# Language-model tower: expert products issued by tile form, memory products alternated between row halves, rest chunks first, new step orders

**Profiler page.** How to read it: one execution, slowest core, us unless ns; L and a number is a source line. 1 busy time by engine, 2 the same in 40 slices (tenths; PEclk the granted TensorE clock), 3 DMA queues, 4 the chain that set the end, 5 groups by cost and what they waited for, 6 DMA issues and landing times.

```text
span 1605.9 us, 27216 instructions
## 1 busy us (share of the span) xinstructions
PE 1414.9 (88%) x8658; PEld 659.0 (41%) x8720; DVE 1121.5 (70%) x2380; ACT 810.9 (50%) x1227; POOL 668.2 (42%) x1245
## 2 busy tenths in 40 slices
PE   0556777999999999999999999999999999999988
PEld 0233353434444444534444444435344444433322
DVE  2326657777777777787777777877777777857454
ACT  0332526465564738374655638283745647363532
POOL 4457374626354453536364444535263424321000
PEclk9756878999999999999999999999999999999989
DMA  4002020202020020302020200202020201111000
GB/s 116 7 7 51 2 51 2 52 9 52 3 52 7 26 31 8 51 8 51 8 48 4 49 8 15 43 8 51 8 51 1 51 2 32 21 30 25 7 7 7
DMA packets 39910, 42.61 MB, mean 27 GB/s; under 512 B 23040, under 2 KB 33664, under 8 KB 38272
## 3 DMA queue, kind: packets, MB, share of 16 engines
q1 hardware_dynamic: 35760, 37.71, 10.2%
q0 software_dynamic: 4096, 4.20, 3.3%
HBM read 27.87 MB, written 14.02 MB: 26 GB/s over the span
## 4 chain that ended last, share of the span: by engine, by line
PE 67%; ACT 13%; DVE 7%; issue 7%; POOL 3%; DMA 1%; SPq 1%; ACTq 0%; DVEq 0%; POOLq 0%
PE psum L408 61%; PE psum L414 4%; ACT pr L766 3%; ACT L800 2%; DVE nm L1015 2%; ACT sl L800 1%; ACT L687 1%; PE psum L492 1%; ACT L692 1%; ACT ab L692 1%; DVE hh L1140 1%; DMA ks<-kscr 1%; DVE hc L977 1%; ACT stT L714 1%; DVE mt L971 1%
## 5 line engine op out<-in xcount | busy, mean ns | idle before, releaser
L800 ACT ACTIVATE sl<-psum 128x1024 f32<-128x1024 f32 x192 | 196.1, 1021 | 282.4 <-PE psum L408 282.1
L1140 DVE TENSOR_TENSOR hh<-psum,sl 128x1024 f32<-128x1024 f32 x192 | 234.2, 1220 | 82.2 <-PE psum L408 52.4
L1015 DVE TENSOR_REDUCE nm<-psum 128x1 f32<-128x384 f32 (+3 forms) x384 | 214.5, 596 | 105.2 <-PE psum L408 104.2
L408 PE MATMUL psum<-xg,w 64*128 64x512 f32 (+2 forms) x1152 | 240.6, 582 | 2.3 <-DVE hh L1140 2.3
L408 PE MATMUL psum<-xh,w 64*128 64x512 f32 x768 | 217.7, 635 | 7.0 <-ACT sl L800 7.0
L408 PE MATMUL psum<-hh,w 128*64 128x512 f32 x768 | 207.0, 625 | 0.4 <-DVE hh L1140 0.4
L766 ACT ACTIVATE pr<-psum 128x512 f32<-128x512 f32 (+1 forms) x352 | 172.1, 563 | 67.1 <-PE psum L408 67.1
L408 PE MATMUL psum<-maskb,identb 128*128 128x128 bf16 x1024 | 198.6, 224 | 5.2 <-issue 2.7
L408 PE MATMUL psum<-qs,ks 128*128 128x256 bf16 (+3 forms) x482 | 115.6, 304 | 29.9 <-ACT pr L766 19.3
L1181 POOL DMA_INDIRECT x<-in_table,idxc x128 | 123.0, 961 | 40.3 <-issue 38.1
L1133 DVE TENSOR_TENSOR xg<-psum,xh 128x512 f32<-128x512 f32 x128 | 86.2, 684 | 75.4 <-PE psum L408 75.4
(11 more groups left out here) (225 smaller groups left out, 2400.1 us busy)
## 6 DMA issues: line engine op xcount, KB each, us to landing
qs<-qscr SPq DMA_DIRECT2D x32, 256.0 KB
qscr<-qp SPq DMA_DIRECT2D x16, 384.0 KB, 2.5
qs<-qscr SPq DMA_DIRECT2D x32, 128.0 KB
out<-ot SPq DMA_DIRECT2D x32, 128.0 KB, 2.0
kscr<-kp SPq DMA_DIRECT2D x16, 192.0 KB, 2.7
ks<-kscr SPq DMA_DIRECT2D x16, 192.0 KB
x<-in_table,idxc POOLq DMA_INDIRECT x128
ks<-kscr SPq DMA_DIRECT2D x16, 128.0 KB
```

What stands on the lines that cost most here:

```text
L408: return pe.matmul(out, lhsT, rhs, start=start, stop=stop, **k)
L800: act.activation(sl[:, u % 2, :, :], h1pair, ACT.Silu).then_inc(s["silu"], 1)
L1015: dve.tensor_reduce(out=nm[:, t, b * NH + h:b * NH + h + m], in_=sring[u % 2][:, 0:m * w].rearrange("p (h w) -> p h w", w=w), axis=AX, op= ...
L1140: tt(out=hh[:, k % 2, :, :], in0=h3pair, in1=sl[:, k % 2, :, :], op=ALU.mult).then_inc(s["hh"], 1)
```

**Timings so far.**

- median of 3 executions: 1609.85 us (1609.79 to 1610.95)
- the profiled execution: 1607.67 us, span 1605.9 us
- mean granted TensorE clock: 0.952 of full speed
- TensorE busy: 1414.9 us, 88% of the span, 8658 instructions
- VectorE busy: 1121.5 us, 70%
- ScalarE busy: 810.9 us, 50%
- GpSimd busy: 668.2 us, 42%
- chain that ended last: PE 67%, ACT 13%, DVE 7%, issue 7%, POOL 3%

**Reference program.**

```python
h = _L0_tok_ref(x, table, 3, 64)                      # gather rows of 64
h = h + _L0_attn_ref(_layernorm(h), ...)              # M = f*M + i*(v k^T), h = sigmoid(o) * (M q)/|n q|, rms norm
h = h + _L0_ffn_ref(_layernorm(h), ...)
# _L0_ffn_ref:
x = x + softmax(causal(q @ k.T / sqrt(HD))) @ v @ wo.T      # q, k with rotary positions
flat = _rmsnorm(x, ln2_w).reshape(-1, Cx)
weights = top2(softmax(flat @ router_w.T))            # 8 experts, normalised
for e in range(8):
    hh = _silu(flat @ w1[e].T) * (flat @ w3[e].T)
    out = out + weights[:, e:e + 1] * (hh @ w2[e].T)
return x + out
```

**Modification.**

- The first up product of chunk k + 1 stood in step d, ahead of the down product of chunk k - 1. It now stands in step c, right ahead of the second up product of chunk k, and step d holds the down product alone. ScalarE's SiLU moves from the d steps to the c steps.
- Of each three chunks the one with the two rests comes first, and a product of one column ahead of it is dropped.
- The weight products (x) contract over all 128 rows (rows 24 to 127 are zero) and no longer over 24.
- Memory products of the two row halves (m2 and m3, m4 and m5) alternate product by product in one step, and write two banks.
- Waits for several banks keep only the highest value for each semaphore. SiLU of chunk 0 waits for the last transposes of the pair before.
- ORDER and the READ strings are new.

```diff
@@ -171,20 +171,20 @@
 
 
 
-        ORDER = ("x0 b38 m0 d0 g1 b39 c0 m1 g2 b5 a32 x1 d1 m2 m3 c1 m4 x2 a33 c2 d2 x3 x4 m5 b40 c3 d3 x5 m6 b41 "
-            "g3 a34 g4 c4 d4 g7 b6 b7 b8 m18 f0 m19 b9 a35 b10 c5 b11 d5 m7 b12 a36 x6 c6 b13 m8 d6 b42 x7 c7 "
-            "m11 b14 b15 m9 b16 b17 m10 a37 d7 b18 g8 c8 b19 g9 d8 e0 e1 b20 c9 g5 m12 b21 d9 b43 b22 c10 m13 "
-            "g18 g17 g6 g10 d10 c11 e2 d11 c22 g19 g11 b23 e7 e8 e11 g12 g13 c23 q0 b24 b25 e12 a38 b26 q1 "
-            "m14 g14 b27 q2 g15 q3 b28 e3 b29 m15 b30 m16 g16 e4 h0 m17 q4 b31").split()
-
-        READ_ACT = ("m0 b38 d0 m1 g1 b39 b5 b40 b41 d1 d2 d3 g4 a34 d4 g7 d5 m7 a36 m8 m11 d6 m10 m12 d7 g8 g9 d8 e0 "
-            "g5 g18 d9 g17 b22 m15 g10 d10 e1 g19 e7 c22 b23 b24 g12 b25 q0 b26 b27 g14 b28 b29 e3 b30 h0 b31").split()
-
-        READ_DVE = ("x0 g1 c0 x1 a32 m2 m3 c1 x2 g2 m4 a33 c2 m5 x3 x4 c3 m6 m18 m19 x5 c4 b6 b7 b8 b9 b10 a35 b11 c5 "
-            "b12 x6 a37 c6 b13 x7 b14 b15 c7 m9 b16 m12 b17 m13 b18 b19 c8 m14 b20 c9 b21 b43 m15 c10 m16 g6 "
-            "c11 e2 m17 g11 e8 c23 g13 e11 e12 e4 q1 q2 g15 q3 g16").split()
-
-        READ_POOL = ("b38 b39 b40 b41 g2 g3 m5 f0 b42 a37 a38 m13 m14 m16 m17 q2 g15 q4 g16").split()
+        ORDER = ("x0 b38 x1 a32 b39 m0 g1 b5 c0 a33 m1 b40 b41 c1 a34 x2 d1 g2 m2 g3 c2 m3 m4 x3 d2 m5 m6 x4 m18 "
+            "d3 x5 x6 c3 g4 a35 m19 g7 m7 c4 b6 m8 b7 c5 b8 b9 d4 b10 a36 d5 b11 m11 b12 m9 d6 b13 m10 b42 c6 "
+            "b14 g8 b15 c7 m12 b16 b17 g9 d7 x7 m13 b18 c8 b19 g5 b20 d8 g18 d9 g17 m14 a37 b21 b43 c9 e0 a38 "
+            "e1 g6 b22 g10 c10 d10 c11 e2 e7 e8 m15 e11 d11 c22 q0 c23 b23 e12 m16 g19 q1 b24 b25 g11 b26 g12 "
+            "b27 e3 g13 g14 q2 q3 g15 b28 q4 e4 b29 b30 h0 m17 f0 b31 g16").split()
+
+        READ_ACT = ("m0 b38 b39 b5 c0 b40 g1 b41 m1 c1 a34 c2 c3 g4 g7 m7 c4 a36 c5 m8 m11 m10 m12 c6 g8 c7 g9 g5 g18 "
+            "c8 c9 m15 e0 e1 g17 c10 b22 g10 g19 e7 c22 q0 b23 b24 b25 g12 b26 b27 g14 b28 b29 b30 e3 h0 b31").split()
+
+        READ_DVE = ("g1 x0 x1 a32 c0 a33 c1 g2 x2 m2 m3 c2 m4 m5 x3 x4 x5 x6 m6 m18 m19 c3 a35 c4 a37 b6 b7 b8 b9 b10 "
+            "b11 c5 b12 m9 m12 b13 m13 c6 b14 b15 b16 b17 c7 b18 m14 x7 b19 c8 b20 b21 m15 b43 c9 m16 c10 g6 "
+            "c11 e2 m17 e8 c23 g11 e11 e12 g13 q1 q2 q3 g15 e4 g16").split()
+
+        READ_POOL = ("b38 b39 b40 b41 g2 g3 m5 f0 b42 a37 a38 m13 m14 m16 m17 g15 q2 g16 q4").split()
 
 
         MAXIMA = [(f"b{6 + 8 * b + 2 * t + x}", b, t, h, m) for b in range(2) for t in range(NT) for x in range(2)
@@ -202,12 +202,14 @@
                     b22=[("mrow", 1)], a32=[("yn", 1)], a33=[("yn", 2)], a34=[("ynT", 1)], a35=[("x2", 1), ("hx", 1)],
                     e0=[("xf", 1)], e2=[("lg", 1)], e3=[("wT", 1)], c23=[("ot", 1)],
                     **{f"x{e}": [("xg", e + 1)] for e in range(NE)})
-        TENANTS = [step for step in ORDER if step in READ]
+        TWIN = dict(m2="m3", m4="m5")
+        TENANTS = [x for step in ORDER if step in READ and step not in TWIN.values()
+                   for x in (step, TWIN.get(step)) if x]
         NTH = {step: 1 + [t for t in TENANTS if t[0] == step[0]].index(step) for step in TENANTS}
 
 
         BUSY = {0: [("b6", "b21"), ("b23", "b30")], 1: [("b6", "b21"), ("b23", "b30")],
-                2: [("h0", f"d{NCH - 2}")], 3: [("h0", f"d{NCH - 2}")],
+                2: [("h0", f"c{NCH - 2}")], 3: [("h0", f"c{NCH - 2}")],
                 4: [("c0", f"c{NCH - 1}")], 5: [("c0", f"c{NCH - 1}"), ("b23", "b30")],
                 7: [("c0", "c22"), ("b24", "b31")]}
 
@@ -218,7 +220,7 @@
 
         BANK, used = {}, {bank: bank for bank in range(8)}
         for step in TENANTS:
-            at = ORDER.index(step)
+            at = ORDER.index({"m3": "m2", "m5": "m4"}.get(step, step))
             free = [bank for bank in range(8) if not taken(bank, at)]
             BANK[step] = min(free, key=used.get)
             used[BANK[step]] = 100 + at
@@ -226,8 +228,9 @@
 
         USERS = [[] for _ in range(8)]
         for step in ORDER:
-            if step in BANK:
-                USERS[BANK[step]].append((step, READ[step]))
+            for x in (step, TWIN.get(step)):
+                if x in BANK and step not in TWIN.values():
+                    USERS[BANK[x]].append((x, READ[x]))
             if step in ("h0", "c0"):
                 for bank, name in {"h0": ((2, "silu"), (3, "silu")), "c0": ((4, "hh"), (5, "hh"), (7, "moT"))}[step]:
                     USERS[bank].append((step, [(name, {"moT": 1}.get(name, NCH))]))
@@ -302,6 +305,24 @@
                 (prev, reads), it = mine[-1], it - 1
             return [(name, upto(name, it - SKEW[prev[0]], k)) for name, k in reads]
 
+        def behind(step, several, it, stages):
+
+            last = {}
+            for bank in several:
+                mine = [u for u in USERS[bank] if u[0][0] in stages]
+                at = [u[0] for u in mine].index(step)
+                back = 0
+                if at == 0:
+                    past = active(it - 1) if type(it) is int else list(SKEW)
+                    mine, back = [u for u in USERS[bank] if u[0][0] in past], 1
+                if at or mine:
+                    prev, reads = mine[at - 1]
+                    for name, k in reads:
+                        key = (-back, k)
+                        if name not in last or last[name][0] < key:
+                            last[name] = key, upto(name, it - back - SKEW[prev[0]], k)
+            return [(name, value) for name, (_, value) in last.items()]
+
         def run(program, engine):
 
             for it in range(FIRST):
@@ -453,9 +474,11 @@
                     n = it - SKEW[step[0]]
                     misc = banks[BANK[step]] if step in BANK else None
                     c, k = step[0], int(step[1:])
-                    if step in BANK:
+                    if step in BANK and step not in TWIN.values():
                         for name, value in before(step, BANK[step], it, stages):
                             pe.wait_ge(s[name], value)
+                    if step in TWIN:
+                        pair = (misc, banks[BANK[TWIN[step]]])
                     if step == "g4":
                         pe.wait_ge(s["xn"], upto("xn", n))
                         four(step, lambda t: xn[:, 2 * t:2 * t + 2, :].rearrange("p b d -> p (b d)"))
@@ -470,21 +493,29 @@
                     if step == "m1":
                         pe.wait_ge(s["uT"], upto("uT", n))
                         four(step, lambda t: uT[:, t * P:(t + 1) * P])
-                    if step in ("m2", "m3"):
-                        b = k - 2
+                    if step == "m2":
                         for t in range(NT):
-                            last = mm(misc[:, t * P:(t + 1) * P], kT[D * b:D * b + D, t * P:(t + 1) * P],
-                                      qT[D * b:D * b + D, t * P:(t + 1) * P])
-                        done(step, last)
-                    if step in ("m4", "m5"):
-                        if step == "m4":
-                            pe.wait_ge(s["ktok"], upto("ktok", n))
-                            pe.wait_ge(s["utok"], upto("utok", n))
-                        par = k - 4
-                        for q in range(NT - par):
-                            last = mm(misc[:, q * P:(q + 1) * P], utok[L * par:L * par + L, q, :],
-                                      ktok[L * par:L * par + L, q, :])
-                        done(step, last)
+                            for b in range(2):
+                                if t == 0 and b:
+                                    for name, value in before(TWIN[step], BANK[TWIN[step]], it, stages):
+                                        pe.wait_ge(s[name], value)
+                                last = mm(pair[b][:, t * P:(t + 1) * P], kT[D * b:D * b + D, t * P:(t + 1) * P],
+                                          qT[D * b:D * b + D, t * P:(t + 1) * P])
+                                if t == NT - 1:
+                                    done(step, last)
+                    if step == "m4":
+                        pe.wait_ge(s["ktok"], upto("ktok", n))
+                        pe.wait_ge(s["utok"], upto("utok", n))
+                        for q in range(NT):
+                            for par in range(2 if q else 1):
+                                r = q - par
+                                if q == 1 and par:
+                                    for name, value in before(TWIN[step], BANK[TWIN[step]], it, stages):
+                                        pe.wait_ge(s[name], value)
+                                last = mm(pair[par][:, r * P:(r + 1) * P], utok[L * par:L * par + L, r, :],
+                                          ktok[L * par:L * par + L, r, :])
+                                if q == NT - 1:
+                                    done(step, last)
                     if step in ("m7", "m8"):
                         pe.wait_ge(s["state"], full("state", n))
```

(54 more changed lines are left out.)

**Predicted.** The prediction took TensorE to bound the kernel: 1.2, 1.3 and 0.9 us saved make 3.4 us a round, 54 us in 16 rounds; less a quarter, about 14 us, for new waits, this gave 1570 us, range 1540 to 1602 us.

**Effect.** Run time went down by 3.6%.

The changed kernel took 1550.82 us (median of 4, 1546.83 to 1560.51) against 1610.4 us before: ratio 0.9639, with a 95% interval of 0.9594 to 0.9683. It is faster by 3.6%. The profiled execution took 1560.51 us, the slowest of the four, span 1558.7 us.

A forecast was written before the change was run, and what follows sets the result against it.

The forecast's parts named there:

- the sum: TensorE work saved by one-column products, tile form changes and memory products: 3.4 us a round, 54 us in 16 rounds.
- TensorE as the bound: Whole kernel: TensorE, busy for 1414.9 of 1605.9 us, sets the time; its savings count 16 times unless a wait replaces them.
- new waits: Last down product, its copy and transposes crowd ahead of the exponentials; ScalarE's maxima copy waits longer: about 14 us taken off.
- the three terms: TensorE savings a round: 1.2 us from one-column products, 1.3 us from tile form changes, 0.9 us from memory products.
- One-column products: Four one-column products a round removed from TensorE, saving about 1.2 us a round.
- Memory products in alternation: Alternating row halves lets TensorE's memory products overlap, saving 0.9 us of about 3.5 us in the four steps.
- Changes of tile form: Joined up products and some six weight products beside down products: at most 15 fewer changes, 0.11 us each, estimated 1.3 us a round.
- The rival: New orders delay the maxima and exponentials by 5 us a round, more than products give back: 1635 us; chance 0.08 slower.

**Why the direction was right and the sum too small.**

The time fell by 59.6 us, from 1610.4 to 1550.8 us; the prediction had 1570 us in a range of 1540 to 1602 us. It rested on TensorE as the bound, on a sum of TensorE work saved of 3.4 us a round, and on a quarter of it taken off for new waits. At the full clock a round is 4.6 us shorter. Of the 73 us that this makes in 16 rounds, 59.6 us arrived: about every second round now holds a stretch at the lower clock that costs 1.6 us, and the last two rounds, in which the pipeline empties, save 1.0 us and nothing. So 1570 us lies as near as it does partly by luck: two of the three terms were too high, one was too low, and one part of the gain was not in the sum.

**The main cause of the gain.** TensorE does the same products, but for four of one column, in less time, and waits no more than before. At the full clock one round of the loop has 80.5 us of busy time on TensorE where it had 84.8 us, the sum of its waits is 3.3 us in both, and the round takes 84.5 us where it took 89.06 us. Neither part of the change did this alone. With all the new product forms under the old orders the kernel took 1690.2 us, and with the new orders and the old forms 1754.7 us, both slower than the kernel before. What this shows is that the new orders need the new forms. That the forms need new orders is shown less well: much of the 80 us that they lost comes from one bank that VectorE frees 3.3 us too late, and no run gave them the old orders with other banks.

**TensorE as the bound: only in part.** The prediction treated TensorE work saved as time saved. In the kernel before this is not so: in a round with 3.4 us at the lower clock TensorE worked 1.7 us longer and the round was 0.7 us longer. With the up products joined and three one-column products dropped under the old orders, TensorE worked 1.4 us less a round, and the round still took 89.46 us, since its waits grew by 1.8 us, at VectorE's maxima and ScalarE's copies. In the changed kernel most of it counts: a stretch at the lower clock adds 1.6 us of work and 1.6 us to the round, and of the 0.9, 0.7 and 1.0 us of work that single forms brought back when they were undone, the round grew by 0.5, 0.3 and 0.8 us.

**One-column products: too high.** The prediction had 1.2 us a round, the whole busy time of the four. Its own rows give more: 3.0 us in 2.25 rounds are 1.3 us. Put back alone into the changed kernel they cost 0.3 us a round of 84.5 us, and the kernel took 1560.7 us. TensorE's busy time rose by 0.7 us, so some of their time overlaps with the products beside them, and another part comes out of waits.

**Memory products in alternation: too high.** The prediction had 0.9 us a round. Taken apart again in the changed kernel they cost 0.5 us a round; in time no difference shows (1553.9 us, against 1550.8 us). TensorE's work rose by 0.9 us, as forecast, but waits took up part of it. The mechanism is there: 14 records take 1.05 us alternating, where 8 of one half took as long before.

**Changes of tile form: the price was about right, the term too small.** The prediction priced a change at 0.11 us and counted 15 at most; it put them at 1.3 us a round, less than 15 times the price, since it expected the new orders to break some groups. The traces have 49 changes of the row part of the tile a round before and 26 after, 23 fewer. With the weight products back on 24 rows there were 10 more changes and the round was 0.8 us longer, so 0.08 us for each; 23 of them are an estimated 1.8 us. Counted by the whole tile, rows or columns, there are 77 changes before, 60 after and 66 with the weight products on 24 rows: 17 fewer, at 0.13 us an estimated 2.3 us. The Trainium skill, "TensorEngine Tiling (Array Packing)", Key Properties, says that changing the tiling mode drains TensorE, where changing the tile within a mode does not. The runs agree with it by their direction: more changes, a longer round. The 23 come from the forms and not from the orders: with all new forms under the old orders the trace has 26 changes of the row part as well, and with the new orders and the old forms 51. Ten of them stand at the weight products, where the prediction counted six products.

**What the sum lacks.** The prediction counted the new orders only as a loss. TensorE's work fell by 4.4 us a round. With all new forms under the old orders it was an estimated 82.2 us a round at the full clock, 2.6 us less than before; the other 1.8 us come only with the new orders. Undone one at a time, alternation, dropped columns and 128 rows make 2.6 us of work and 1.6 us of the 4.6 us of a round. Joining the up products (with three columns dropped, which counts these twice) cut 1.4 us of work under the old orders. Put apart again in the changed kernel, on top of the columns put back, they cost an estimated 4.1 us of work a round. So the parts don't add up one by one, and which new neighbours make the 1.8 us is open.

**New waits: nothing in the sum, and in another place.** The prediction took off 14 us for waits ahead of the exponentials, behind the last down product and the copy of the maxima. These did not come: the old waits for ScalarE's exponentials and SiLU, 1.4 and 1.3 us a round, fell to under 0.2 us and to none. TensorE now waits 2.1 us a round at the first expert step for VectorE, which centres the next pair (takes its mean off) ahead of the weighted inputs and the tail. With 3.3 us before and after, the sum of the waits cost nothing; that the 13 us which did not arrive are near the 14 us taken off is luck. Behind this wait the clock falls to 1.2 GHz for 3.4 us in about every second round, which takes 1.6 us longer. With the centring moved behind the weighted inputs and the tail's first step, and nothing else changed, the kernel took 1525.1 us. So this one place cost the change 26 us, an estimated 19 us (1.2 us in each of 16 rounds) by the shorter round at the full clock, and the rest by the lower clock.

**The rival: wrong for this kernel.** The prediction's way to slower had the maxima and the exponentials delayed by 5 us a round. In the changed kernel TensorE waits under 0.2 us a round for the exponentials. Waits that outgrow the saved work are what partial changes showed, mostly in other places. Moving the joined up product back cost 140 us, with 5.2 us more of waits a round, most of all for VectorE's expert product, besides more work. The alternated memory products alone under the old orders took 1682.8 us, since a bank was then in use for 3.3 us too long. Waits for the maxima came too: 2.5 us a round with the new orders and the old forms, and 1.1 us with the up products joined under the old orders.

**What to carry to other kernels.**

In a software pipeline that keeps TensorE busy for nine tenths of the time, products of one tile form belong side by side, and the order, with the banks that hang on it, has to be made anew for them: here forms alone cost 5%, much of it by one bank, and orders alone 9%. Judge such a change by the length of a round at the full clock and by the sum of TensorE's waits in it, not by the total time, which scattered by 0.9% in the kernel after, with the stretches at the lower clock. Then look at the largest wait that is left: what the waiting engine's supplier does just before may be work of the next pair that can stand later.

**What the runs showed of the hardware.**

**A wait of 2 us can cost more than 2 us.** In the profiled execution of the kernel after, the granted clock fell to 1.2 GHz for 3.4 us behind a wait of 2.1 us in about every second round. With the memory products alternated under the old orders it fell for 6.8 us behind a wait of 3.3 us in every round. The first costs 1.6 us more. The stretch comes in one round and not in the next, at the same wait: with the weight products on 24 rows, none of eight profiled rounds has one, and the wait is still 2.1 us. Nor does it need a wait of 2 us: with the up products joined under the old orders no wait is over 1.6 us, and six of eight rounds have a stretch. The kernel after scatters more (1546.83 to 1560.51 us) than the one before (1609.79 to 1611.17 us), and its time follows the mean clock of the execution: 1546.83 us at 0.956, 1550.02 at 0.951, 1551.61 at 0.949, 1560.51 at 0.944.

**The centring is slower where GpSimd's product started first.** VectorE in the kernel after, then in the kernel with the centring later, then GpSimd in the kernel after, and last GpSimd in the kernel with the centring later:

```profile
873.03 0.83 DVE L884 TENSOR_SCALAR st<-st 128x8 f32<-128x8 f32 x1
873.89 1.72 DVE L887 TENSOR_TENSOR xc<-x,st 128x512 f32<-128x512 f32 x1
```

```profile
856.85 0.17 DVE L884 TENSOR_SCALAR st<-st 128x8 f32<-128x8 f32 x1
857.05 0.69 DVE L887 TENSOR_TENSOR xc<-x,st 128x512 f32<-128x512 f32 x1
```

```profile
872.56 1.26 POOL L1224 TENSOR_TENSOR wqx<-ek,wqx 128x512 f32<-128x512 f32 x1 [1.23 <-DVE ek L944]
873.79 1.27 POOL L1273 TENSOR_TENSOR t<-t 64x512 f32<-64x512 f32 x1
```

```profile
857.19 1.57 POOL L1278 TENSOR_TENSOR t<-t,qp 128x512 f32<-128x512 f32 x1 [1.86 <-ACT qp L763]
```

The same two instructions took 2.55 us beside two products of GpSimd, and 0.86 us where GpSimd was idle as they started. The first ended with the GpSimd product that it ran beside (873.86 and 873.82 us). Where xc had started first, it kept its 0.69 us, and the GpSimd product that started 0.14 us after it took 1.57 us, against 1.15 us for the same product at 876.91 us in the kernel after. The difference of 1.7 us stands ahead of the weighted inputs in VectorE's order; that it makes as much of the wait of 2.1 us is an estimate, since no run moved GpSimd's products alone. The Trainium skill, "GPSIMD Engine Reference", Specifications, says that GpSimd shares its SBUF interfaces with VectorE, with contention for VectorE instructions in a 2-port performance mode or with two SBUF inputs. The trace agrees for xc, which has two. For st, which has one tensor input, no run shows the mode that it ran in.
